# Four cross-attention layers on one core: new step orders for the four engines, new PSUM banks, two waits re-aimed

## What was changed

All numbers of all five plans are replaced, on all four engines, and with them the order of the steps; all sixteen strings of banks are replaced too. Three lines of code that took an order for granted are made to name what they need. The first step of `S3` in the new order, and not always `m == 0`, waits for all `K3` and `Q3`. `km` of layer 0 waits until the last `f` matmul of the group before has read the room that it shares. `rms_rows` waits for all `exp3` of the group before.

```diff
@@ PLANS, plan 2 (groups 2 to 13), PE: cut @@
-            shift.0.0.2@-36.9131 shift.0.0.1@-35.2685 PT.0.0.1@-6.0216 v.1@-4.1237 PT.0.0.0@-3.7500 PT.0.0.2@-2.0643
-            v.0@-0.2105 PT.0.0.3@7.1848 S.0.1@7.8204 O.0.0@9.0784 shift.0.1.2@9.3389 shift.0.1.0@11.0237
...
+            shift.0.0.2@-31.152 shift.0.0.3@-31.151 v.0@-7.523 v.1@-3.226 PT.0.0.2@0.242 PT.0.0.0@0.244
+            PT.0.0.1@2.466 S.0.1@7.322 shift.0.1.0@14.221 PT.0.0.3@14.411 shift.0.1.2@15.124 shift.0.1.3@16.393
...
@@ PLANS, plan 4 (group 15), PE: cut @@
-            S3.3@159.3840 out3.0@162.6800 shift3.3.0@163.7790 O3.1@164.1680 shift3.3.1@167.0620 PT3.2.0@168.9370
...
+            v3.4@268.985 rows@269.902 S3.1@272.889 S3.0@276.377 shift3.1.1@276.719 shift3.1.0@278.953
+            shift3.0.1@280.912 shift3.0.0@281.584 S3.2@281.878 S3.3@284.470 v3.0@285.068 PT3.0.0@292.009
...
@@ BANKS: one of sixteen strings @@
-    7: "36135113061013327410464063635442114323100533105372657007051013133005643531317613356424642270373601202246564413050303170",
+    7: "41254253102076513142604750177671760546572744072453750256665541765111621426753063367537514254667542404241671131252521121",
...
@@ code @@
 BEFORE = occupants()
+LEADER = {}
+for _kind, _index, _group in PROGRAM["PE"]:
+    LEADER.setdefault((_kind, _group), _index)
...
-                    if m == 0:
+                    if (m,) == LEADER["S3", g]:
                         pe.wait_ge(*k3_ready.whole(g))
                         pe.wait_ge(*q3_ready.whole(g))
...
                     dve.wait_ge(*k_filled(g, l))
+                    if g and l == 0:
+                        dve.wait_ge(*ffn_step(g - 1, 0, FT - 1))
...
                     if g:
-                        dve.wait_ge(*exp3_ready(g - 1, DUOS - 1, 1))
+                        dve.wait_ge(*exp3_ready.whole(g - 1))
```

More of the change, by code:

```diff
@@ L60 @@
[L60 to L64, removed]
@@ L70 @@
[L70 to L74, removed]
@@ new lines @@
+            f.1.0@108.783 f.1.1@111.487 f.1.2@112.076 f.1.3@112.684 ag@113.117 gp@117.162 v3.0@117.295 k3.3@118.874
+            k3.4@118.979 v3.4@120.561 v3.1@120.873 v3.3@120.922 v3.7@122.657 k3.7@124.352 lnT.2@124.353 lnF.2@126.205
+            q3.6@131.273 q3.7@131.274 q3.3@132.246 q3.0@133.683 q3.4@133.852 q3.2@134.200 q3.5@134.437 q3.1@134.438
+            S3.1@139.647 S3.0@141.065 rows@142.366 shift3.1.0@143.133 shift3.0.0@145.628 shift3.0.1@145.809
+            shift3.1.1@147.361 S3.2@147.847 PT3.0.0@148.123 PT3.0.1@149.257 shift3.2.0@150.509 shift3.2.1@150.510
@@ new lines @@
+            O3.0@151.515 S3.3@154.659 PT3.1.1@156.588 PT3.1.0@158.686 shift3.3.1@158.833 shift3.3.0@159.160
+            O3.1@160.301 out3.0@166.563 PT3.2.1@167.321 PT3.2.0@167.322 out3.1@167.727 O3.2@169.621 PT3.3.0@173.846
+            PT3.3.1@174.704 O3.3@177.992 out3.2@181.822 out3.3@196.648""",
+        "ACT": """
+            c_high@-103.531 qm.0@-41.448 exp.0.0.2@-41.446 exp.0.0.1@-20.971 exp.0.0.3@-20.775 K3.2@3.416
+            exp.0.0.0@39.759 exp.0.1.2@41.137 K3.0@47.958 probT.0.0.2@54.052 exp.0.1.3@54.053 probT.0.0.3@57.240
+            exp.0.1.1@58.702 probT.0.0.1@58.703 probT.0.0.0@59.148 exp.0.1.0@60.961 probT.0.1.2@64.730
+            probT.0.1.1@65.256 probT.0.1.3@68.761 probT.0.1.0@74.991 V3.5@74.993 V3.2@74.994 ln_out.0@74.995
+            relu.0@74.996 relu.1@75.258 K3.6@78.861 relu.2@78.923 relu.3@80.649 ln_out.1@88.452 qm.1@91.266
+            exp.1.0.0@91.513 K3.5@94.321 exp.1.0.3@94.815 exp.1.0.1@98.070 exp.1.0.2@103.637 probT.1.0.0@105.530
+            probT.1.0.3@107.427 K3.1@107.482 exp.1.1.1@108.937 exp.1.1.2@109.812 exp.1.1.3@109.937 exp.1.1.0@110.254
+            probT.1.0.1@110.255 probT.1.0.2@110.562 V3.6@110.601 probT.1.1.1@111.177 probT.1.1.2@113.423
+            probT.1.1.0@113.425 probT.1.1.3@113.556 gelu@116.813 route@123.192 K3.3@124.335 gate@125.264 V3.0@125.747
+            V3.4@126.230 V3.3@126.231 V3.1@126.232 V3.7@126.234 K3.4@129.330 K3.7@129.331 yn_high@131.585
+            Q3.6@134.307 square@137.597 Q3.0@140.823 Q3.7@140.932 Q3.4@140.934 Q3.2@140.935 Q3.3@142.056 Q3.5@142.138
+            Q3.1@143.178 exp3.1.0@145.088 exp3.0.0@147.451 exp3.0.1@147.546 exp3.1.1@149.869 prob3T.0.0@151.363
+            prob3T.0.1@154.137 exp3.2.0@157.644 exp3.2.1@157.832 ctx3.0.1@162.208 ctx3.0.0@162.209 prob3T.1.1@164.545
+            prob3T.1.0@167.425 exp3.3.1@169.053 exp3.3.0@169.104 ctx3.1.1@169.592 ctx3.1.0@172.599 prob3T.2.0@177.072
+            prob3T.2.1@178.347 ctx3.2.1@183.728 prob3T.3.0@183.819 prob3T.3.1@184.220 ctx3.2.0@187.476
+            ctx3.3.0@189.922 ctx3.3.1@190.736""",
@@ new lines @@
+        "DVE": """
+            xT@-179.065 c_low@-50.530 km.0@-27.151 vm.1@-25.016 vis@-17.321 max.0.0.0@-16.666 max.0.0.2@-7.202
+            max.0.0.1@-3.058 max.0.0.3@4.112 sum.0.0.2@14.077 vm.0@14.078 sum.0.0.3@14.079 sum.0.0.0@15.100
+            max.0.1.2@15.102 sum.0.0.1@27.140 max.0.1.3@29.499 max.0.1.1@37.644 sum.0.1.2@38.357 max.0.1.0@38.923
+            sum.0.1.3@42.702 sum.0.1.1@46.491 sum.0.1.0@54.131 km.1@58.052 ctx.0.0@60.298 ctx.0.1@60.561
+            attout.0@62.367 stats.0@63.108 z.0@67.877 ffn.0@67.878 stats.1@69.904 z.1@72.738 gv@72.740
+            max.1.0.0@82.790 max.1.0.3@86.027 max.1.0.1@89.104 sum.1.0.0@89.105 max.1.0.2@89.106 sum.1.0.3@89.906
+            sum.1.0.1@90.464 sum.1.0.2@90.465 max.1.1.1@91.185 max.1.1.2@92.332 max.1.1.0@92.334 max.1.1.3@92.378
+            sum.1.1.1@92.651 sum.1.1.2@92.917 sum.1.1.0@92.923 sum.1.1.3@92.924 ctx.1.0@99.448 ctx.1.1@99.450
+            attout.1@104.506 ffn.1@112.409 agree@112.410 amax@116.545 gate_pre@121.815 vis_route@127.622 fuse@127.623
+            stats.2@128.302 z.2@129.510 y_gamma@129.511 y_beta@133.788 yn@133.818 yn_low@133.820 rms_own@135.898
+            max3.1.0@142.601 max3.0.0@142.602 rms_rows@143.536 max3.0.1@143.537 max3.1.1@145.561 sum3.0.1@145.562
+            sum3.0.0@147.456 max3.2.0@148.630 max3.2.1@149.306 sum3.1.1@151.774 sum3.1.0@155.687 sum3.2.1@155.688
+            max3.3.1@157.431 max3.3.0@157.503 sum3.2.0@170.726 sum3.3.1@174.348 sum3.3.0@186.056 out@208.732""",
@@ new lines @@
+        "POOL": """
+            xb@-164.313 norm.0.0.2@-74.906 norm.0.0.3@-13.388 norm.0.0.0@-9.175 norm.0.0.1@-9.173 norm.0.1.2@-5.011
+            norm.0.1.3@0.200 norm.0.1.1@1.113 norm.0.1.0@15.477 rstd.0@15.920 rstd.1@55.784 norm.1.0.0@59.653
+            norm.1.0.3@84.393 norm.1.0.1@88.094 norm.1.0.2@89.189 norm.1.1.1@89.359 norm.1.1.2@94.752
+            norm.1.1.0@105.827 norm.1.1.3@111.598 rstd.2@162.177 rms@163.442 norm3.0.1@164.624 norm3.0.0@165.288
+            norm3.1.1@165.289 norm3.1.0@166.862 norm3.2.1@166.949 norm3.2.0@171.162 norm3.3.0@178.387
+            norm3.3.1@187.289""",
@@ new lines @@
+            f.1.3@104.991 ag@117.488 gp@118.661 k3.3@118.879 v3.5@120.016 k3.7@121.662 v3.2@121.663 v3.6@122.180
+            v3.0@122.808 k3.5@123.184 v3.3@123.185 k3.4@123.187 v3.7@123.188 lnT.2@124.890 v3.4@126.326 lnF.2@128.821
+            q3.1@130.358 q3.3@133.638 q3.5@133.639 q3.7@134.189 q3.4@134.909 q3.0@136.121 q3.6@137.433 q3.2@138.335
+            rows@139.476 S3.0@139.477 shift3.0.0@144.153 shift3.0.1@144.857 S3.1@145.034 shift3.1.0@145.510
+            PT3.0.1@151.016 shift3.1.1@153.241 PT3.0.0@153.484 S3.2@154.127 O3.0@159.103 shift3.2.0@161.661
@@ new lines @@
+            S3.3@164.872 shift3.2.1@164.873 PT3.1.0@165.229 PT3.1.1@165.230 O3.1@169.660 shift3.3.1@170.185
+            shift3.3.0@170.419 PT3.2.1@173.375 out3.0@173.376 out3.1@174.852 PT3.2.0@175.923 O3.2@176.882
+            PT3.3.0@178.104 PT3.3.1@178.190 O3.3@180.408 out3.2@182.561 out3.3@194.931""",
+        "ACT": """
+            c_high@-93.384 qm.0@-4.379 exp.0.0.1@0.035 exp.0.0.3@0.617 exp.0.0.2@8.691 exp.0.0.0@10.589
+            probT.0.0.1@24.244 exp.0.1.1@24.245 probT.0.0.3@24.933 exp.0.1.3@24.934 exp.0.1.2@29.913 exp.0.1.0@31.101
+            probT.0.0.0@31.102 probT.0.0.2@32.669 probT.0.1.3@32.710 probT.0.1.1@33.736 probT.0.1.0@34.786
+            probT.0.1.2@34.788 ln_out.0@39.929 relu.1@40.620 relu.0@41.651 relu.3@41.994 relu.2@41.995
+            ln_out.1@54.582 qm.1@58.144 exp.1.0.0@69.365 exp.1.0.1@74.096 exp.1.0.2@74.325 exp.1.0.3@76.371
+            K3.2@77.068 exp.1.1.1@84.001 probT.1.0.0@84.002 K3.0@85.071 probT.1.0.1@85.425 exp.1.1.0@85.426
+            exp.1.1.2@86.860 probT.1.0.3@91.570 probT.1.0.2@91.571 K3.6@92.941 exp.1.1.3@92.971 probT.1.1.2@93.185
+            V3.1@94.648 probT.1.1.0@95.157 probT.1.1.1@98.776 probT.1.1.3@98.804 gelu@106.812 route@114.340
+            K3.1@119.316 V3.5@119.317 K3.3@119.321 V3.0@119.842 K3.5@120.809 gate@122.711 K3.4@123.143 V3.2@123.790
+            V3.7@124.192 V3.3@127.548 K3.7@127.549 yn_high@129.333 V3.6@129.335 square@130.025 Q3.3@132.144
+            V3.4@132.342 Q3.5@133.268 Q3.7@135.642 Q3.0@135.676 Q3.4@137.679 Q3.1@137.680 Q3.6@139.799 Q3.2@140.021
+            exp3.0.0@147.554 exp3.0.1@149.270 exp3.1.0@150.037 prob3T.0.1@150.874 prob3T.0.0@155.652 exp3.1.1@155.887
```

(128 more changed lines are left out.)

390 lines of the change are left out of this document (97 added, 293 removed).

## The program it belongs to

```python
# L0: 16 heads of 8, causal mask (row 0 set to zero), layer norms around a ReLU FFN of 512
attn = softmax(where(j < i, q @ k.T / sqrt(8), -1e30)); x = layer_norm(x + (attn @ v) @ Wo + bo)
x = layer_norm(x + relu(x @ W1 + b1) @ W2 + b2)
# L1: 16 heads of 8, no mask, GELU FFN of 512
x = x + softmax(q @ k.T / sqrt(8)) @ v @ Wo + bo;  x = x + gelu(x @ W1 + b1) @ W2 + b2
# L2: gated fusion with the mean of the context, then a layer norm
fused = x + gate * (softmax(2 * agreement, over tokens) * vision_proj);  x = layer_norm(fused)
# L3: 16 heads of 64 on the RMS-normed x
x = x + softmax(q @ k.T) @ v @ wo
```

## Baseline

| what | before |
|---|---|
| time, median of 3 runs | 1482.91 us (1477.45 to 1483.3) |
| span of the profiled execution | 1479.9 us |
| PE busy | 1400.7 us, 95% of the span |
| DVE, ACT, POOL busy | 1069.0 us (72%), 961.1 us (65%), 504.4 us (34%) |
| PE's share of the chain that ended last | 77%; then DVE 12%, ACT 4%, POOL 4% |

### Profiler output for the unedited kernel

How to read it: one execution, slowest core, us unless ns; L and a number is a source line. 1 busy time by engine, 2 the same in 40 slices (tenths; PEclk the granted TensorE clock), 3 DMA queues, 4 the chain that set the end, 5 groups by cost and what they waited for, 6 DMA issues and landing times.

```text
span 1479.9 us, 48812 instructions
## 1 busy us (share of the span) xinstructions
PE 1400.7 (95%) x20359; PEld 1034.4 (70%) x20359; DVE 1069.0 (72%) x2647; ACT 961.1 (65%) x1879; POOL 504.4 (34%) x539
## 2 busy tenths in 40 slices
PE   5789999999999999999999999999999999999987
PEld 3456766767677676767768676776867767686756
DVE  6477768677786867778676776867678686777743
ACT  4255767667676766767577676767757676666755
POOL 3131513325243341513324251332524234151402
PEclk9889999999999999999999999999999999999999
DMA  4000000000000000000000000000000000000000
GB/s 146 15 2 2 4 22 3 23 1 17 9 3 24 2 24 2 17 9 3 23 2 24 2 3 22 3 23 2 17 8 3 23 17 9 2 10 1 3 8 10
DMA packets 27798, 20.01 MB, mean 14 GB/s; under 512 B 1088, under 2 KB 27200, under 8 KB 27328
## 3 DMA queue, kind: packets, MB, share of 16 engines
q1 hardware_dynamic: 27584, 16.90, 3.9%
HBM read 12.70 MB, written 4.19 MB: 11 GB/s over the span
## 4 chain that ended last, share of the span: by engine, by line
PE 77%; DVE 12%; ACT 4%; POOL 4%; issue 3%; DMA 0%; SPq 0%; POOLq 0%; DVEq 0%; ACTq 0%
PE bank L775 63%; PE bank L784 13%; ACT prob L1154 2%; DVE sums L1490 1%; POOL rstd L1214 1%; DVE z L1401 1%; ACT probT L1086 1%; POOL prob L1227 1%; DVE stats L1386 1%; DVE half_ctx L1355 1%; DVE negmax L1484 1%; POOL prob L1207 1%; DVE negmax L1336 1%; DVE aT L1362 1%; DVE amax L1414 1%
## 5 line engine op out<-in xcount | busy, mean ns | idle before, releaser
L1207 POOL TENSOR_TENSOR prob<-prob,rinv 128x512 f32<-128x512 f32 x256 | 261.5, 1043 | 327.2 <-DVE rinv L1343 326.6
L784 PE MATMUL bank<-cst,prob 128*128 128x128 f32 x1536 | 208.6, 276 | 12.0 <-POOL prob L1227 6.1
L1227 POOL TENSOR_TENSOR prob<-prob,rinv 128x512 f32<-128x512 f32 x128 | 132.6, 1043 | 222.6 <-DVE rinv L1494 222.1
L784 PEld LDWEIGHTS bank<-cst,prob 128*128 128x128 f32 x1536 | 172.6, 141 | 47.9 <-issue 37.6
L1086 ACT ACTIVATE probT<-bank 128x512 f32<-128x512 f32 x256 | 140.1, 602 | 97.5 <-PE bank L784 94.9
L1079 ACT ACTIVATE prob<-bank 128x512 f32<-128x512 f32 x256 | 141.8, 603 | 73.7 <-PE bank L775 73.4
L1336 DVE TENSOR_REDUCE negmax<-bank 128x8 bf16<-128x512 f32 x256 | 161.3, 682 | 35.7 <-PE bank L775 35.7
L1341 DVE TENSOR_REDUCE sums<-prob 128x8 f32<-128x512 f32 x256 | 167.4, 654 | 19.7 <-ACT prob L1079 19.2
L775 PE MATMUL bank<-negmax,ident_b 128*128 128x512 bf16 x384 | 125.4, 389 | 8.0 <-DVE negmax L1336 4.2
L1154 ACT ACTIVATE prob<-bank,rms_rows 128x256 f32<-128x256 f32 x256 | 105.9, 481 | 37.3 <-PE bank L775 37.3
L775 PEld LDWEIGHTS bank<-wt,Q 128*128 128x128 f32 x1024 | 121.7, 192 | 7.9 <-issue 5.9
(11 more groups left out here) (168 smaller groups left out, 2982.4 us busy)
## 6 DMA issues: line engine op xcount, KB each, us to landing
x_in<-in_x SPq DMA_DIRECT2D x16, 256.0 KB, 3.0
c_in<-in_ctx SPq DMA_DIRECT2D x16, 256.0 KB, 3.3
out<-y SPq DMA_DIRECT2D x16, 256.0 KB, 2.3
Q<-in_split_weights SPq DMA_DIRECT2D x1, 1536.0 KB, 9.1
wt<-in_weights SPq DMA_DIRECT2D x1, 1024.0 KB, 10.7
wt<-in_weights SPq DMA_DIRECT2D x1, 640.0 KB, 6.1
wt<-in_weights SPq DMA_DIRECT2D x4, 128.0 KB, 10.3
cst<-in_constants SPq DMA_DIRECT2D x1, 229.0 KB, 2.6
```

Source lines behind the costliest of these rows:

```text
L784: last = nc.tensor.transpose(o[:, k * P:(k + 1) * P], src(k), ident)
L1207: nc.gpsimd.tensor_tensor(pr, pr, ri, ALU.mult).then_inc(norm_ready.sem, 1)
L1227: nc.gpsimd.tensor_tensor(pr, pr, ri, ALU.mult).then_inc(norm3_ready.sem, 1)
```

## On the chip

The kernel now needs 2.9% less time.

| what | before | after |
|---|---|---|
| time, median | 1481.33 us (1477.45 to 1483.3, four runs) | 1436.41 us (1435.2 to 1444.62, four runs) |
| span of the profiled execution | 1479.9 us | 1435.5 us |
| mean granted TensorE clock | 0.988 | 0.998 |

The ratio is 0.9712, with a 95% interval from 0.9682 to 0.9742: faster by 2.9%, or 45 us, where 13 us were predicted.

A forecast was written before the change was run, and what follows sets the result against it. TensorE was taken to bound the kernel. From 1483 us, 5 us in the opening, 6 us in the middle groups and 2 us at the end were subtracted, giving 1470 us, with a range from 1449 to 1493 us.

The forecast's parts named there:

- the mechanism of the waits: Whole kernel: the change can only move the time TensorE waits, plus what a matmul's neighbours do to its length.
- the opening: First plans, 0 to 178 us: K and V matmuls moved forward fill about 5 us of 36.5 us idle TensorE time.
- the middle rounds: Twelve middle groups: about 0.5 us gained in each, 6 us, out of 1.9 us idle TensorE time per group.
- K and V matmuls as fillers: Opening: K and V matmuls moved forward were to fill about 5 us of TensorE's idle time.
- whatever the neighbours of a matmul do to its length: All matmuls: their length may shift with what runs beside them; no size was given.
- The end: Last 40 us: V3 and K3 matmuls kept as fillers win about 2 us of 8.7 us idle TensorE time.
- The rival: Middle groups: one late 1.5 us wait, twelve times, costs 18 us, giving 1501 us; slower by over 0.5% had chance 0.28.

## Afterwards

### Why the prediction was wrong in size

The main cause of the measured 44.9 us (1481.33 to 1436.41 us) is that TensorE, which bounds the kernel, waits less and runs at its full clock: its idle time fell from 79.2 to 51.1 us and its busy time, for the same matmuls, from 1400.7 to 1384.4 us, with a mean granted clock of 0.998 in place of 0.988. The prediction, 1470 us, had the mechanism of the waits, and mis-sized both of its large terms: the opening and the middle rounds.

- **That TensorE sets the time, and that its work stays the same: right.** It is busy 95% and then 96% of the span, and its share of the chain that ended last rose from 77% to 92%. The three edited waits were said to protect data done long before; none of them shows among TensorE's waits in the new kernel.
- **The opening, 5 us predicted, was mis-sized.** By 265 us the new kernel is about 19 us ahead (269 matmuls of 69 ns), and the last matmul of group 2's second feed-forward (`f`) starts 21.7 us earlier. Idle time up to there fell by 11.6 us, and the clock rose from 0.89 to 0.98 in the first 90 us. The prediction said that a fuller opening "also runs a little faster" and gave that no price. It is worth about 6 us by itself: after the 3.9 us wait ahead of group 0's layer norm the old kernel ran at 0.65 and 0.50 of the clock until 56 us. With idle matmuls put into six of the old kernel's waits, and nothing else changed, the clock stayed at 1.00 from 40 to 100 us and the time fell from 1481.01 to 1474.82 us. The prediction also saw only K and V matmuls as fillers. The new order starts whole groups earlier: group 1's first projection (`q` of layer 0) at 56.5 in place of 62.5 us, group 2's at 107.1 in place of 138.0 us.
- **The middle, 6 us predicted, was mis-sized.** From 265 to 1225 us the lead grows by a further 267 matmuls, about 18 us, and from group 2 to group 15 by 18.6 us, 1.4 us in each of thirteen rounds, where 0.5 us of 1.9 us idle time were expected. The old order met four short waits per round (on the exponentials, the normalised probabilities, their transposes, and the layer norm), 1.5 us together from 436 to 875 us; the new one meets none, but stands 2.9 us there in two stalls that no other engine ends. The step that failed is the size of what the order can fill, 0.5 us a round: from 265 to 1225 us, eleven rounds, idle time fell from 19.9 to 7.4 us, which is 1.1 us a round and 12.5 of the 18 us. The rest would be busy time, about 0.4 us a round, an estimate; the prediction named such a change ("whatever the neighbours of a matmul do to its length") and put it at nothing. Nor do the waits add up one by one. With the largest alone taken out of the old kernel's middle rounds, the time was 1482.61 against 1481.25 us: the wait moved to the next steps of the chain (8.1 us of waits in five rounds before and then). That they pay when they go together, and that they go because other matmuls stand between the steps of each chain, is read from the trace of the new kernel; no run takes them out together in another way.
- **The end, 2 us predicted,** brought about 7 us by the matmul count, 4 us by the start of group 15's last `f`; idle time behind 1225 us fell from 19.4 to 15.7 us. The clock gave nothing there: idle matmuls in the old kernel's last waits raised it from 0.91 to 0.98 in the closing stretch, and won no time.
- **The rival, one late wait of 1.5 us in every middle group (1501 us),** did not occur, but is real. With one matmul step of the new order (`S3.2`, a quarter of layer 3's scores) moved behind both transposes that followed it (`PT3.0`), and the banks given anew, a wait of 1.0 us came into every round and stalls doubled, and the time was 1459.43 us, 23 us above the new kernel.
- **How much is each part's own?** With four K and V steps of the new opening moved from ahead of group 0's first layer norm to behind its feed-forward, the time was 1444.24 us, 7.8 us worse, of which 2.8 us arise at that place; the new kernel is 16.5 us ahead of the old one by the end of group 0's second feed-forward, so most of the opening's lead is not these four steps. Kernels that join the old opening to the new middle (1479.85 us) or the new opening to the old middle (1477.29 us) each lost 11 to 13 us where the orders meet. Their pace away from the joint agrees with two separate gains, but no run shows either gain alone in the time. Nor does any run part the new order from the new banks.

### What to carry to other kernels

Where one engine bounds the kernel, count how much of its work is done by a given time, in both traces: the lead shows where time was won, while the list of waits only shows where it was visible. Waits in a chain of small steps are priced as a set, since taking out one may only move it to the next, as it did here, and waits of TensorE in an opening are priced with the clock behind them, here 6 us. To undo a global order for a part of the groups makes a joint with its own cost, so read such a run by stretches, away from the joint.
